# Gated delta rule on one core: the two running sums of decays placed apart, and the reciprocals of key and query norms made separate instructions

### What is the reference?

```python
q = q / (norm(q) + EPS);  k = k / (norm(k) + EPS)
alpha = sigmoid(h @ alpha_w + alpha_b)      # a decay for each head and key channel
beta = sigmoid(h @ beta_w + beta_b)
def step(s, inp):                           # one token after the other
    s = s * at[..., None]
    u = einsum('bhd,bhdv->bhv', kt, s)
    s = s + bt * (kt[..., None] * (vt - u)[..., None, :])
    out = einsum('bhdv,bhd->bhv', s, qt)
```

### What was edited?

VectorE's `decay_sum` is called once for each chunk: for the first ahead of `fourth_power`, for the second behind `y_scaled` and ahead of `scaled_q`. One reciprocal over both norms becomes two, the key's first; `spread_k` waits for the first of them, and `spread_q` for the second. GpSimd's `exponents` waits for the sum of its own chunk.

```diff
 def exponents(u, m, p, c):
-    if c == 0:
-        pool.wait_ge(s["n"], 2 * m + 2 + START)
+    pool.wait_ge(s["n"], 2 * m + (c + 1) + START)
...
-def decay_sum(m, p):
+def decay_sum(m, p, c):
     dve.wait_ge(s["a_log"], m + 1 + START)
-    for c in range(CB):
-        part = n2[p][:, c].rearrange("p h t -> p (h t)")
-        nc.vector.tensor_tensor_scan(part, carry_on[:], part, 0.0, ALU.mult, ALU.add).then_inc(s["n"], 1)
+    part = n2[p][:, c].rearrange("p h t -> p (h t)")
+    nc.vector.tensor_tensor_scan(part, carry_on[:], part, 0.0, ALU.mult, ALU.add).then_inc(s["n"], 1)
...
-    dve.wait_ge(s["norm_inv"], 2 * m + 1 + START)
-    nc.vector.reciprocal(rows[:, 0:2], rows[:, 0:2]).then_inc(s["norm_inv"], 1)
+    dve.wait_ge(s["norm_inv"], 3 * m + 1 + START)
+    for j in range(2):
+        nc.vector.reciprocal(rows[:, j], rows[:, j]).then_inc(s["norm_inv"], 1)
...
     late_factors(u, n, p, 1)
+    decay_sum(m, 1 - p, 0)
     fourth_power(u)
     norm_rows(m)
     new_state(u, n, 1)
-    decay_sum(m, 1 - p)
     scaled_k(m, 1 - p)
     y_sums(u)
     level_32_16(u, 1)
     scaled_kb(m, 1 - p)
     y_scaled(u)
+    decay_sum(m, 1 - p, 1)
     scaled_q(m, 1 - p)
...
 def spread_k(m):
...
-    pe.wait_ge(s["norm_inv"], 2 * m + 2 + START)
+    pe.wait_ge(s["norm_inv"], 3 * m + 2 + START)
...
 def spread_q(m):
+    pe.wait_ge(s["norm_inv"], 3 * m + 3 + START)
     pe.wait_ge(s["kb_ready"], 2 * m + 2 + START)
```

More of the change, by code:

```diff
@@ L1577, in _ @@
                 decay_min(0, 0)
-                decay_sum(0, 0)
+                decay_sum(0, 0, 0)
+                decay_sum(0, 0, 1)
                 norm_rows(0)
```

### What does the profiler show before the change?

One profiled execution on the slowest core, in us unless ns is written; L12 is line 12 of the kernel. 1 busy time (PEld: TensorE's weight loads), 2 busy tenths in 40 slices (PEclk: granted clock), 3 DMA queues, 4 the chain that ended last, 5 costly groups with the idle time before them and its releaser, 6 DMA issues. The chain is left out here.

```text
span 4634.4 us, 148225 instructions
## 1 busy us (share of the span) xinstructions
PE 3983.1 (86%) x66004; PEld 2675.4 (58%) x66005; DVE 2334.3 (50%) x3430; ACT 1919.1 (41%) x2823; POOL 1425.7 (31%) x1334
## 2 busy tenths in 40 slices
PE   8788888778689884699999999899998989979988
PEld 4333333323434552587887788788887878844433
DVE  4433344333231114466666766676676666634437
ACT  2222222222211111465665666566556656622223
POOL 0000000000030003456665566566666665600001
PEclk9888889988699997799999999999999999989999
DMA  3000000000410112100000000000000000010000
GB/s 120 4 0 0 0 13 6 0 0 0 174 36 15 37 35 92 51 11 10 7 11 11 11 7 11 11 7 11 11 11 8 11 10 10 8 66 20 26 0 37
DMA packets 76163, 105.13 MB, mean 23 GB/s; under 512 B 7408, under 2 KB 58416, under 8 KB 73264
## 3 DMA queue, kind: packets, MB, share of 16 engines
q1 hardware_dynamic: 65328, 73.54, 4.6%
q10 hardware_dynamic: 7168, 14.17, 0.8%
q0 software_dynamic: 3072, 8.39, 0.6%
HBM read 68.16 MB, written 27.92 MB: 21 GB/s over the span
## 5 line engine op out<-in xcount | busy, mean ns | idle before, releaser
L588 POOL MEMSET c_zeros<- 128x256 f32 x1 | 0.3, 311 | 1210.3 <-POOLq L51 1210.3
L1480 DVE TENSOR_TENSOR d_rhs_lv<-d_qk,d_ex 128x256 f32<-128x256 f32 x386 | 260.9, 729 | 0.0
L2070 PE MATMUL f_bank<-f_y,f_w 128*128 128x512 f32 x512 | 225.8, 598 | 15.4 <-DVE f_y L2115 15.4
L1707 PE MATMUL d_f<-d_rows,d_pick 64*128 64x128 f32 x1584 | 122.6, 295 | 67.7 <-DVE d_qk L1455 42.6
L2070 PEld LDWEIGHTS f_bank<-f_y,f_w 128*128 128x128 f32 x512 | 97.4, 191 | 142.1 <-issue 125.8
L1135 POOL TENSOR_TENSOR d_lhs_diag<-d_kb,d_ex 128x512 f32<-128x512 f32 x65 | 147.4, 2267 | 103.5 <-ACT d_exs L1272 98.8
L409 PE MATMUL l_bank<-y,w 128*128 128x512 f32 x256 | 129.6, 671 | 51.7 <-DVE y L451 51.7
L131 ACT ACTIVATE l_norm_square<-l_norm_centre 128x1024 f32<-128x1024 f32 x24 | 25.4, 1057 | 357.4 <-DVE l_norm_centre L144 357.4
L1509 DVE COPY_PREDICATED d_UQ<-d_level_masks,d_Z 128x256 f32<-128x256 uint32 x256 | 99.2, 437 | 140.6 <-issue 112.9
L1152 POOL TENSOR_TENSOR d_MMi<-d_MM,d_masks 128x512 f32<-128x512 f32 x64 | 81.6, 1275 | 240.4 <-ACT d_MM L1276 240.4
L1707 PEld LDWEIGHTS d_f<-d_rows,d_pick 64*128 64x128 f32 x1584 | 103.7, 197 | 83.1 <-issue 63.7
(11 more groups left out here) (358 smaller groups left out, 10537.1 us busy)
## 6 DMA issues: line engine op xcount, KB each, us to landing
sorted_in<-c_zeros SPq DMA_DIRECT2D x1, 5248.0 KB, 27.1
c_r_in<-sorted_in SPq DMA_DIRECT2D x40, 128.0 KB, 2.0
sorted_out<-c_r_y ACTq DMA_DIRECT2D x40, 128.0 KB, 1.7
c_gate<-in_expert_gate SPq DMA_DIRECT2D x9, 512.0 KB, 13.5
c_up<-in_expert_up SPq DMA_DIRECT2D x9, 512.0 KB, 14.3
c_down<-in_expert_down SPq DMA_DIRECT2D x9, 512.0 KB, 14.9
d_xb<-x SPq DMA_DIRECT2D x34, 128.0 KB, 3.0
d_x_res<-x SPq DMA_DIRECT2D x33, 128.0 KB, 2.5
```

What stands on the lines that cost most here:

```text
L1480: last = nc.vector.tensor_tensor(rhs_lv[:, l, :, j].rearrange("p h (m t) -> p h m t", t=half), blocks(qk2[p][:, c, :, j], half)[:, :, :, 1 ...
L1707: mm = nc.tensor.matmul(ps[:, P * hp:P * hp + P], pick[HALF[y], G4 * y + hp], rows[HALF[y], j], start=True, stop=True)
L2070: mm = nc.tensor.matmul(dst[m % 2][:], w[:, k, P * m:P * m + P], y2[:, k], start=(k == 0), stop=(k == KD - 1))
```

### How fast was the old version?

| | |
|---|---|
| time, median of 3 | 4628.68 us (4623.36 to 4631.74) |
| profiled execution: time, span | 4636.23 us, 4634.4 us |
| busy in the span: PE, VectorE (DVE), ScalarE (ACT), GpSimd (POOL) | 3983.1, 2334.3, 1919.1, 1425.7 us |
| granted TensorE clock, mean | 0.94 of full speed |
| from one `norm_rows` to the next, six of them from 2499.6 to 2833.2 us | 66.7 us |
| products that spread norms and beta (L1707), idle time of PE ahead of them | 67.7 us, of which 42.6 for the scaled keys (L1455) |
| logarithm of the decays in the block shown below (ACT L1239) | 2624.76 to 2625.82 us |

### What was predicted before the run?

TensorE, working in order, and VectorE handing it values were taken to set each block of about 66.8 us. A mean gain of 0.75 us over 32 blocks made 24 us, hence 4605 us, range 4578 to 4633.

### Faster or slower?

Run time stayed within half a per cent, down by 0.40%.

| | before | after |
|---|---|---|
| time, median (range) | 4627.33 us (4623.36 to 4634.65), 10 runs | 4608.98 us (4602.24 to 4617.36), 10 runs |
| ratio after to before | | 0.9960, 95% interval 0.9951 to 0.9969 |
| span of the profiled execution | 4634.4 us | 4611.7 us |
| VectorE busy | 2334.3 us | 2300.9 us |

The change makes the kernel 18.4 us faster, 18.35 / 32 = 0.57 us for each block of 128 tokens.

The account below looks back on a forecast made before the run.

Parts of the forecast that it names:

- the forecast of 24 us: Whole kernel: half of the blocks gain, 0.75 us on average, over 32 blocks, 24 us in all.
- the queries' chain: VectorE's work up to the scaled queries, which release the value product: 1.95 us sooner if TensorE spreads key norms soon enough.
- The first sum is free in the wait for the fourth power: VectorE idles 2.14 us ahead of the fourth power, enough for one sum of 1.69 us.
- The sum's size, 1.69 us, half of a pair of 3.38 us: Each running sum on VectorE was taken as 3.38/2 = 1.69 us.
- Half of the blocks gain nothing, the others 1.5 us: Blocks without TensorE's 1.45 us issue stall gain about 1.5 us; half of the blocks gain, 0.75 us on average.
- the limit named: TensorE's spread of the key norms, if late, limits the gain; late in every block, the time is 4635 us.
- the block for which no gain was forecast: Block with the spread starting at 2635.23 us: keys gain only 1.3 us, queries end within 0.2 us of before.
- The key half of the reciprocals ready 0.8 us sooner: On VectorE, with the reciprocal split, the key half is ready 0.8 us sooner.
- The 0.15 us for a second reciprocal: VectorE's reciprocals grow from 1.75 us to about 1.90 us; 0.15 is subtracted from the scaled queries' gain.
- The second sum ahead of the scaled queries gives part back: The second sum fills VectorE's 0.41 us gap; with a late spread it holds back queries and value product about 0.2 us.
- GpSimd gets the first sum earlier, but that adds nothing by itself.: GpSimd's earlier input gains nothing by itself, as ScalarE's exponentials still come behind the values.

### Why was the prediction right in size, and where it missed?

The kernel became 18.4 us faster (ratio 0.9960, 0.9951 to 0.9969), against a forecast of 4605 us within 4578 to 4633; 4609.0 us was measured.

**The main cause.** The running sum of the first chunk's decays left the busiest stretch of VectorE for a wait that was there anyway. With the sums moved and the reciprocals left as one the kernel took 4604.3 us against 4628.2, the full gain; with only the first sum moved (and the reciprocals apart) it took 4613.4 us. Two chains got shorter by that: VectorE's to the scaled queries, which release the value product (0.83 us earlier in each block), and the one from GpSimd's exponents, started 1.9 us earlier, through ScalarE's exponentials to its copy of the values (0.97 us earlier). Both end ahead of the output product on TensorE, which came 0.81 us earlier. With GpSimd's start put back by 1.2 of these 1.9 us, which put its end back by 1.8, the queries still came 0.71 us earlier than in the kernel before, but the time was 4633.4 us against 4629.1: nothing was left of the gain. So the second chain had to get shorter. That the first had to as well was not tried by itself; in the changed kernel TensorE waits for the scaled queries ahead of the value product in every block, 26.0 us in all. That the forecast of 24 us came so near the 18.4 is thus in part luck: it was added up from the queries' chain alone, and that chain alone brought nothing.

**The first sum is free in the wait for the fourth power.** Right for VectorE. In the block looked at it started right behind the factors, and 1.20 us of waiting remained after it. GpSimd paid for it: its instruction beside the sum took 1.90 us, against 1.27 before, and as it goes on from there to the exponents of the next block without a gap, they start about 0.6 us later than they could.

**The sum's size, 1.69 us, half of a pair of 3.38 us.** In the kernel before no sum took that: the second of the pair took 1.19 us and the first either 1.21 us or, in 21 of the 33 pairs, 2.27 us, because GpSimd's long product of keys and queries was still running. So the move took 2.27 us out of the busy stretch in the block looked at, and put 1.21 us back ahead of the queries, where the forecast had 1.69 for both. In the new places the mean is 1.245 us, against 1.551.

**Half of the blocks gain nothing, the others 1.5 us.** The mean of 0.75 us for each block was near the 0.83 us measured at the queries, and the limit named was right: TensorE's spread of the key norms becomes the limit, at 2.01 us behind the reciprocals against 2.10 before, and VectorE waited 36.5 us for it in all, against 2.2. But the block for which no gain was forecast gained: its keys started 1.70 us sooner and its queries ended 0.85 us sooner, where the forecast had 1.3 and at most 0.2. The clean division into two kinds of block was not there; queries ended between 10.4 and 13.4 us behind the reciprocals. Of the 0.81 us at the output product, 0.64 us is left in the length of the block in the trace, and 0.57 us in the times. Where the rest went was not followed.

**The key half of the reciprocals ready 0.8 us sooner.** It was, and it brought nothing. With the reciprocals and their waits split and the sums left where they were the kernel took 4638.7 us against 4628.2. The loss came with TensorE's part of the split: with the sums left, two reciprocals and one common wait it took 4630.2 us against 4629.1, no measurable difference. The 0.15 us for a second reciprocal that the forecast charged was not seen either: the two took 1.76 us from start to end, against 1.75 for one.

**The second sum ahead of the scaled queries gives part back.** Right: TensorE's wait ahead of the value product grew from 9.6 to 28.9 us. With both sums moved, but the second one behind the scaled queries, the time was 4587.9 us, another 21 us less.

**"GpSimd gets the first sum earlier, but that adds nothing by itself."** This step missed. That ScalarE's exponentials come behind the copy of the values holds for the last ones alone; the first and second stand ahead of that copy. Whether it brings anything alone was not tried; that the gain hangs on it is shown by the 4633.4 us with GpSimd held back.

### What carries over to other kernels?

An operation inside the busiest stretch of an in-order engine is worth moving into a wait of that engine that exists anyway, and the next thing to read is who was fed by it: the gain may hang on the engine that got its input earlier. Where two chains end at the same product, shortening one can be worth nothing until the other follows, as here for the queries' chain; hold one back in an experiment to see it, and look at where its work ends, not only at where it starts. A finer wait needs a consumer whose next partner is ready too: norms spread earlier helped nobody while VectorE was still busy with the sums.

### What did the runs show of the hardware?

**A running sum on VectorE and an instruction on GpSimd hold each other up, and the one that starts later pays.** The kernel before, VectorE and then GpSimd, in a block where GpSimd's product (L1169) ended before the sums began:

```profile
2502.65 2.33 DVE L1443 TENSOR_TENSOR_SCAN d_n<-d_carry_on,d_n 128x512 f32<-128x512 f32 x2
```

```profile
2500.21 2.41 POOL L1169 TENSOR_TENSOR d_kqG<-d_qk,d_exs 128x1024 f32<-128x1024 f32 x1
```

In another block, where the sums began at 2634.35 us, that product ran 1.19 us into them, and the pair took 3.38 us:

```profile
2633.19 2.35 POOL L1169 TENSOR_TENSOR d_kqG<-d_qk,d_exs 128x1024 f32<-128x1024 f32 x1
```

All single sums of that kernel, shortest, median and longest in ns:

```profile
L1443 DVE TENSOR_TENSOR_SCAN d_n<-d_carry_on,d_n x66: 1191/1206/2284, 1895.6 to 4047.2; 128x512 f32<-128x512 f32 x66
```

One of the pair thus took 3.38 - 1.2 = 2.2 us. It is not that the sum runs at half its speed: where the product ran 1.2 us into it, it took 2.27 us, and where the product ran 1.9 us into it, in the kernel with the second sum right behind the new state, it took 2.95 us. Either way it ended about 1.1 us after the product, nearly its length alone, as if it had waited the product out. The product itself took 2.35 us in the mean of the 21 blocks with such a sum and 2.37 us in the other 43 passes, so there VectorE alone paid. In the other order GpSimd pays. The changed kernel starts the first sum at 2617.08 us, it takes its 1.21 us, and the GpSimd instruction that starts behind it takes 1.90 us; in the kernel before it stood by itself and took 1.27 us:

```profile
2617.45 1.90 POOL L1147 TENSOR_TENSOR d_N2i<-d_N,d_masks 128x512 f32<-128x512 f32 x1 [1.66 <-ACT d_N L1275]
```

```profile
2629.30 1.27 POOL L1148 TENSOR_TENSOR d_N2i<-d_N,d_masks 128x512 f32<-128x512 f32 x1 [1.64 <-ACT d_N L1276]
```

The Trainium skill, GPSIMD Engine Reference, section "Specifications", says that GpSimd shares its SBUF interfaces with VectorE and that VectorE's instructions with two SBUF inputs contend for them; the sum reads two (the carry mask and the decays), and this trace agrees, with 1.2 us against 2.2.

**Splitting a wait on TensorE cost time.** Splitting the wait for the norms cost 10.5 us in the old order of the sums (ratio 1.0020), while the two reciprocals behind a common wait cost nothing (1.0003). Set against that kernel with the common wait, the split one began the spread 0.34 us earlier and the scaled keys only 0.07 us earlier, and the queries ended 0.25 us later. Whether it is the earlier spread or the wait instruction added to TensorE's program is open.
